# Three last stages of a graph network handed over by pairs of row blocks

## What was changed

`output_phase`, the second graph layer and `edge_phase` get loops written out over 13 pairs of blocks. A class `RowNorm` takes the layer norm by groups of blocks (two in the first two stages, 13 in the last) with `bn_stats` and `bn_aggr`. Inside the output loop each pair is normalised, turned, projected with the second layer's weight and scaled into `z`; `z` and three tile buffers outlive the stage, and the first three tiles are requested from there. Rows are divided one pair ahead, with six row buffers in place of two. A new `second_phase` takes the place of `gcn_phase` there: three tile buffers, three accumulators, and per pair the layer norm, the turn and the projections that yield `h`, `dst` and `src`; the edge stage's first three row blocks are requested from it. `edge_phase` then begins with its loop; its end divides and adds block by block and normalises and stores in two halves. `gcn_phase` remains for layer 0.

```diff
+TILE_BUFS = 3
+ACC_BUFS = 3
+O_BUFS = 6
...
+class RowNorm:
...
+    def moments_of(self, nc, link, x, t):
+        v, last = nc.vector, self.blocks(t)[-1]
+        for i in self.blocks(t):
+            ins = v.bn_stats(self.stats[:, i, :], x[:, i, :])
+        link(ins)
+        for i in self.blocks(t):
+            ins = v.bn_aggr(self.moments[:, i, :], self.stats[:, i, :])
+        link(ins)
+        var = self.moments[:, self.blocks(t)[0]:last + 1, 1:2].rearrange("p i a -> p (i a)")
+        v.tensor_scalar(self.columns(self.var, t), var, EPS, None, ALU.add).then_inc(self.var_ready, 1)
+
+    def root(self, nc, act, t):
+        act.wait_ge(self.var_ready, t + 1)
+        nc.scalar.activation(self.columns(self.rstd, t), self.columns(self.var, t), ACT.Sqrt).then_inc(self.root_ready, 1)
+
+    def scale(self, nc, dve, link, x, t):
+        dve.wait_ge(self.root_ready, t + 1)
+        inverse_root(nc, link, self.columns(self.rstd, t), self.columns(self.tmp, t), self.columns(self.var, t))
+        for i in self.blocks(t):
+            ins = nc.vector.tensor_scalar(x[:, i, :], x[:, i, :], self.moments[:, i, 0:1], self.rstd[:, i:i + 1],
+                                          ALU.subtract, ALU.mult)
+        ins.then_inc(self.normed, 1)
...
+class Second:
...
+        self.w = mem.sb("g2w", [P, F])
+        self.z = mem.sb("g2z", [P, BLOCKS, F])
+        self.tile = [mem.sb(f"g2tile{b}", [P, BLOCKS, P]) for b in range(TILE_BUFS)]
+        self.w_loaded, self.loaded = mem.sem("g2w_loaded"), mem.sems("g2loaded", TILE_BUFS)
+
+    def load(self, sp, adj_t, i):
+        b = i % TILE_BUFS
+        sp.dma_start(self.tile[b][:, :, :].rearrange("p j q -> p (j q)"), adj_t[i].rearrange("p j q -> p (j q)")
+                     ).then_inc(self.loaded[b], LOAD)
...
+class Edge:
...
+        self.h = mem.sb("e_h", [P, BLOCKS, F])
+        self.dst = mem.sb("e_dst", [P, NP])
+        self.src = mem.sb("e_src", [P, BLOCKS])
+        self.nat = [mem.sb(f"e_nat{b}", [P, NP]) for b in range(EDGE_LOADS)]
+        self.w_loaded, self.loaded = mem.sem("e_w_loaded"), mem.sems("e_loaded", EDGE_LOADS)
+
+    def load(self, sp, adj, i):
+        b = i % EDGE_LOADS
...
+def output_phase(nc, keep, wo, o_rows, adj_t, w2, second):
...
         @block.sync
         def _(sp):
             sp.dma_start(w[:, :, :].rearrange("p c h -> p (c h)"), wo).then_inc(w_loaded, LOAD)
...
+            for i in range(BLOCKS):
+                if i >= O_BUFS:
+                    sp.wait_ge(turned, i - O_BUFS + 1)
+                sp.dma_start(o[i % O_BUFS][:, :, :], rows[i]).then_inc(loaded[i % O_BUFS], LOAD)
+                if i == O_BUFS - 1:
+                    sp.dma_start(second.w[:, :], w2).then_inc(second.w_loaded, LOAD)
+                    for b in range(TILE_BUFS):
+                        second.load(sp, adj_t, b)
 
         @block.tensor
         def _(pe):
+            def turn_x(t):
+                pe.wait_ge(norm.normed, t + 1)
+                if t:
+                    pe.wait_ge(x_copied, t)
+                for b in range(2):
+                    ins = nc.tensor.transpose(x_bank[:, P * b:P * (b + 1)], x[:, 2 * t + b, :], keep.ident[:, :])
+                ins.then_inc(x_turned, 1)
+
+            def project(t):
+                pe.wait_ge(x_copied, t + 1)
+                if t:
+                    pe.wait_ge(z_ready, t)
+                for b in range(2):
+                    ins = nc.tensor.matmul(xw_bank[:, F * b:F * (b + 1)], x_t[t % 2][:, P * b:P * (b + 1)],
+                                           second.w[:, :], start=True, stop=True)
+                ins.then_inc(xw_done, 1)
+
             pe.wait_ge(w_loaded, LOAD)
             for h in range(HEADS):
                 ins = nc.tensor.transpose(ps[:, P * h:P * (h + 1)], w[:, :, h], keep.ident[:, :])
             ins.then_inc(w_turned, 1)
             pe.wait_ge(w_copied, 1)
...
+            pe.wait_ge(second.w_loaded, LOAD)
+            for t in range(pairs):
+                for i in (2 * t, 2 * t + 1):
+                    pe.wait_ge(scaled, i + 1)
+                    if i >= 2:
+                        pe.wait_ge(copied, i - 1)
                     for h in range(HEADS):
...
+                        at = QCOLS * (i % 2) + P * h
+                        ins = nc.tensor.transpose(ps[:, at:at + P], o[i % O_BUFS][:, h, :], keep.ident[:, :])
+                    ins.then_inc(turned, 1)
+                for i in (2 * t, 2 * t + 1):
+                    pe.wait_ge(copied, i + 1)
+                    if i >= 2:
+                        pe.wait_ge(added, i - 1)
+                    at = BANK * (4 + i % 2)
                     for h in range(HEADS):
...
+                        ins = nc.tensor.matmul(ps[:, at:at + F], o_t[i % 2][:, h, :], w_t[:, h, :],
                                                start=h == 0, stop=h == HEADS - 1)
...
+                    ins.then_inc(projected, 1)
+                if t >= 1:
+                    turn_x(t - 1)
+                if t >= 2:
+                    project(t - 2)
+            turn_x(pairs - 1)
+            project(pairs - 2)
+            project(pairs - 1)
 
         @block.scalar
         def _(act):
...
+            def copy_x(t):
+                act.wait_ge(x_turned, t + 1)
+                if t >= 2:
+                    act.wait_ge(xw_done, t - 1)
+                nc.scalar.activation(x_t[t % 2][:, :], x_bank, ACT.Copy).then_inc(x_copied, 1)
+
+            for t in range(pairs):
+                for i in (2 * t, 2 * t + 1):
+                    act.wait_ge(turned, i + 1)
+                    if i >= 2:
+                        act.wait_ge(projected, i - 1)
+                    nc.scalar.activation(o_t[i % 2][:, :, :].rearrange("p h r -> p (h r)"),
+                                         ps[:, QCOLS * (i % 2):QCOLS * (i % 2 + 1)], ACT.Copy).then_inc(copied, 1)
+                if t >= 1:
+                    copy_x(t - 1)
+                norm.root(nc, act, t)
+            copy_x(pairs - 1)
 
         @block.vector
         def _(dve):
             v = nc.vector
+            link = Chain(dve, chain)
+
+            def divide(i):
+                row = o[i % O_BUFS]
+                dve.wait_ge(loaded[i % O_BUFS], (i // O_BUFS + 1) * LOAD)
+                v.reciprocal(inv[i % 2][:, :], row[:, HEADS, :]).then_inc(inverted, 1)
+                dve.wait_ge(inverted, i + 1)
+                v.tensor_tensor(row[:, 0:HEADS, :], row[:, 0:HEADS, :],
+                                inv[i % 2][:, :].unsqueeze(1).to_broadcast([P, HEADS, P]), ALU.mult).then_inc(scaled, 1)
+
+            def scale_z(t):
+                dve.wait_ge(xw_done, t + 1)
+                v.tensor_tensor(second.z[:, 2 * t:2 * t + 2, :], xw_bank.rearrange("p (i f) -> p i f", f=F),
+                                bcast(keep.deg2[:, 2 * t:2 * t + 2], F), ALU.mult).then_inc(z_ready, 1)
+
             dve.wait_ge(w_turned, 1)
             v.tensor_copy(w_t[:, :, :].rearrange("p h f -> p (h f)"), ps[:, 0:QCOLS]).then_inc(w_copied, 1)
...
+def second_phase(nc, keep, adj_t, adj, w3, second, edge):
+
...
+        @block.sync
+        def _(sp):
+            sp.dma_start(edge.w[:, :], w3).then_inc(edge.w_loaded, LOAD)
+            for i in range(TILE_BUFS, BLOCKS):
+                sp.wait_ge(acc_ready, i - TILE_BUFS + 1)
+                second.load(sp, adj_t, i)
+            for b in range(EDGE_LOADS):
+                edge.load(sp, adj, b)
+
+        @block.tensor
+        def _(pe):
+            def turn_x(t):
+                pe.wait_ge(norm.normed, t + 1)
+                if t:
+                    pe.wait_ge(x_copied, t)
+                for b in range(2):
+                    ins = nc.tensor.transpose(x_bank[:, P * b:P * (b + 1)], x[:, 2 * t + b, :], keep.ident[:, :])
+                ins.then_inc(x_turned, 1)
+
+            def project(t):
+                pe.wait_ge(x_copied, t + 1)
+                if t:
+                    pe.wait_ge(h_copied, 2 * t)
+                for b in range(2):
+                    nc.tensor.matmul(h_bank[:, F * b:F * (b + 1)], x_t[t % 2][:, P * b:P * (b + 1)], edge.w_t[:, :],
+                                     start=True, stop=True)
+                nc.tensor.matmul(dst_bank, edge.by_dst[:, :], x_t[t % 2][:, :], start=True, stop=True).then_inc(h_done, 1)
+
+            for i in range(BLOCKS):
+                b, t = i % TILE_BUFS, i // 2
+                pe.wait_ge(second.loaded[b], (i // TILE_BUFS + 1) * LOAD)
+                if i >= ACC_BUFS:
+                    pe.wait_ge(added, i - ACC_BUFS + 1)
+                for j in range(BLOCKS):
+                    ins = nc.tensor.matmul(acc[i % ACC_BUFS], second.tile[b][:, j, :], second.z[:, j, :],
+                                           start=j == 0, stop=j == BLOCKS - 1)
+                ins.then_inc(acc_ready, 1)
+                if i == 0:
+                    pe.wait_ge(edge.w_loaded, LOAD)
```

(180 more changed lines are left out.)

150 lines of the change are left out of this document (34 added, 116 removed).

## What the kernel has to compute

```python
# layer 1: attention; its last step
out = out.reshape(n, h * d)            # h = 8, each row of values divided by its softmax sum
x = layernorm(x + out @ Wo.T)
# layer 2
a_hat = adj + eye
d = rsqrt(sum(a_hat, -1))
x = layernorm(x + relu((a_hat * d[:, None] * d[None, :]) @ x @ W + b))
# layer 3
H = x @ weight.T
alpha_src, alpha_dst = sum(H * att_src[0], -1), sum(H * att_dst[0], -1)
C = alpha_src[None, :] + alpha_dst[:, None]
Tau = adj.T * exp(maximum(0.2 * C, C))
Z = adj.T * (Tau / sum(Tau, 1, keepdims=True)) @ H
x = layernorm(x + Z)
```

## Where the time went without the edit

| | us or share |
|---|---|
| median of the runs | 11505.47 |
| the profiled execution's own time | 11497.9 |
| its span | 11496.1 |
| TensorE (PE) busy | 10376.2 (90%) |
| VectorE (DVE) busy | 9955.6 (87%) |
| ScalarE (ACT) busy | 10348.3 (90%) |
| GpSimd (POOL) busy | 8142.1 (71%) |
| mean granted TensorE clock | 0.972 |

### Profiler output for the unedited kernel

How to read it: one execution, slowest core, us unless ns; L and a number is a source line. 1 busy time by engine, 2 the same in 40 slices (tenths; PEclk the granted TensorE clock), 3 DMA queues, 4 the chain that set the end, 5 groups by cost and what they waited for, 6 DMA issues and landing times. The chain is left out here.

```text
span 11496.1 us, 371057 instructions
## 1 busy us (share of the span) xinstructions
PE 10376.2 (90%) x138570; PEld 5332.6 (46%) x138570; DVE 9955.6 (87%) x10280; ACT 10348.3 (90%) x8546; POOL 8142.1 (71%) x4114
## 2 busy tenths in 40 slices
PE   4749999999999999999799999999999999999877
PEld 4614555555445555554344444444444444444473
DVE  7348999999989999999799999999899999999738
ACT  3149999999999999999899999999999999999705
POOL 0007888888878888888688888888788888888500
PEclk7979999999999999999899999999999999999988
DMA  8694444444444444443533333333433333333344
GB/s 327 223 255 66 62 62 62 62 61 61 79 76 61 61 61 61 62 62 56 93 54 55 55 54 54 54 54 55 92 55 55 55 55 55 54 55 54 67 173 161
DMA packets 505792, 943.18 MB, mean 82 GB/s; under 512 B 100727, under 2 KB 453374, under 8 KB 454686
## 3 DMA queue, kind: packets, MB, share of 16 engines
q1 hardware_dynamic: 505724, 942.28, 42.3%
HBM read 799.88 MB, written 142.00 MB: 82 GB/s over the span
## 5 line engine op out<-in xcount | busy, mean ns | idle before, releaser
L1058 DVE SCALAR_TENSOR_TENSOR a_probs<-ps,a_adj 128x768 f32<-128x768 f32 (+1 forms) x9216 | 8973.6, 1019 | 781.5 <-PE ps L948 661.7
L1033 POOL TENSOR_TENSOR a_pool_probs<-a_pool_probs,a_adj 128x768 f32<-128x768 f32 (+1 forms) x4096 | 8125.6, 1984 | 1862.1 <-ACT a_pool_probs L1008 1862.1
L1013 ACT ACTIVATE a_probs<-a_probs 128x1536 f32<-128x1536 f32 (+3 forms) x4096 | 8212.0, 2005 | 14.1 <-DVE a_probs L1058 13.8
L948 PE MATMUL ps<-a_q,a_k 34*128 34x384 f32 (+1 forms) x26624 | 4455.3, 406 | 654.4 <-ACT a_pool_probs L1008 369.5
L1008 ACT ACTIVATE a_pool_probs<-ps 128x768 f32<-128x768 f32 (+1 forms) x4096 | 4491.8, 1097 | 33.2 <-PE ps L948 33.1
L968 PE MATMUL ps<-a_probs,a_v 128*9 128x192 f32 (+1 forms) x73728 | 4011.4, 340 | 0.0
L948 PEld LDWEIGHTS ps<-a_q,a_k 34*128 34x128 f32 x26624 | 2176.8, 185 | 3186.7 <-ACT a_pool_probs L1008 1191.3
L968 PEld LDWEIGHTS ps<-a_probs,a_v 128*9 128x9 f32 x73728 | 1944.6, 91 | 1278.2 <-issue 123.6
L968 PE MATMUL ps<-a_pool_probs,a_v 128*9 128x192 f32 (+1 forms) x32768 | 2217.5, 342 | 2.2 <-POOL a_pool_probs L1033 2.2
L968 PEld LDWEIGHTS ps<-a_pool_probs,a_v 128*9 128x9 f32 x32768 | 486.9, 88 | 987.7 <-issue 981.7
L127 ACT ACTIVATE g_rstd<-g_stat 128x26 f32<-128x26 f32 x2 | 0.5, 225 | 433.3 <-DVE g_stat L118 433.3
(11 more groups left out here) (181 smaller groups left out, 2070.0 us busy)
## 6 DMA issues: line engine op xcount, KB each, us to landing
a_k<-k_parts SPq DMA_DIRECT2D x2048, 208.0 KB
a_v<-v_ext SPq DMA_DIRECT2D x512, 117.0 KB, 3.4
adj_t<-tr SPq DMA_DIRECT2D x26, 1664.0 KB, 6.4
g0tile<-adj_t SPq DMA_DIRECT2D x26, 1664.0 KB, 6.8
g2tile<-adj_t SPq DMA_DIRECT2D x26, 1664.0 KB, 7.0
nat<-in_adj SPq DMA_DIRECT2D x25, 1663.5 KB, 9.9
e_nat<-in_adj SPq DMA_DIRECT2D x25, 1663.5 KB, 6.9
a_q<-q_parts SPq DMA_DIRECT2D x2048, 12.0 KB
```

The costliest lines, as they stand in the source:

```text
L948: ins = nc.tensor.matmul(ps[:, place + bank:place + bank + half], k_tile[b][row:row + SCORE_ROWS, P * j:P * (j + 1)].bitcast(F32R), q_tile ...
L1013: nc.scalar.activation(sums, sums, ACT.Exp, scale=2.0).then_inc(sums_exped, 1)
L1033: nc.gpsimd.tensor_tensor(flat(k), flat(k), adj_c[:, j, :], ALU.mult).then_inc(multiplied, 1)
L1058: v.scalar_tensor_tensor(out=halves(flat(k)), in0=score(j), scalar=SCALE / 2, in1=halves(adj_c[:, j, :]), op0=ALU.mult, op1=ALU.add).then_ ...
```

## Expected

It took TensorE as the output loop's longest worker, though not its only limit, as it waits for VectorE's divisions. Savings of 103 us less 10 for filling and draining gave 93 us, hence 11412 us, range 11375 to 11455.

## Measured

Change in run time: -1.1%.

The changed kernel takes 11373.78 us (median of four runs, 11372.24 to 11377.4) against 11498.9 us for the kernel before, run beside it: a ratio of 0.9892, 95% interval 0.9879 to 0.9904. That range was taken from 11505.47 us and so stood for a gain of 50 to 130 us; the gain lies inside it, and the time falls just outside because the kernel before came out 6.6 us lower in these runs. The profiled execution spans 11371.2 us; before it was 11496.1 us.

A forecast was written before the change was run, and what follows sets the result against it.

The forecast's parts named there:

- the output loop: Loop ending attention: most of TensorE's 49.5 us of waits for divided rows go, about 15 us of work enters, 28 us saved.
- The second layer's loop: Second layer's matmuls: tiles loaded ahead remove 19.0 us of waits, turns and projections put in about as much, so zero.
- The edge tail: End of the edge stage: 3.63 us passes over everything traded for 26 small instructions each, 3 us saved.
- Filling and draining: Deduction for filling and draining the pairs of blocks: 10 us taken off the 103 us sum.
- the terms for the norms and openings: Stretches behind the two loops: 15 and 20 us saved before the second layer's tiles, 16 and 21 us before the edge loop.
- The norm and opening of the second layer: Between output loop and first tile: norm leaves some 15 us, the 22 us opening about 20 us; 35 us together.
- its norm with the edge opening: Between the second layer's matmuls and the edge loop: layer norm gives back 16 us, opening saves 21 us; 37 us together.
- The feared way to a slower end: Small norm instructions hold up 26 pairs by some 8 us each, over 200 us more, about 11620 us; slower: chance 0.03.

## Review

### Why the prediction was right in kind and too small

**The cause of the gain.** Three things make up the 125 us, and the first is the largest. Rows divided one pair ahead, so that TensorE does not wait for VectorE's divisions and runs at its full clock: done alone in the old kernel, that took 63 us off (11499.99 to 11436.77 us), and undone alone in the changed kernel it cost 75 us. The handovers and the tail behind the first tile: they took 472.5 us before and 421.6 us after, and with the old output stage put back they still took 419.1 us, so these 51 us stand on their own. The layer norm, turns and projection moved into the output loop are worth the small rest: with dividing ahead alone the way from the first turn of Wo to the first tile took 127.2 us (84.1 us of loop, 43.1 us of norm and opening), in the changed kernel 120.0 us. By the traces the three are 68, 51 and 7 us.

**The step that failed: the output loop, 28 us forecast, 41.8 measured.** It was priced by TensorE: waits of 49.5 us that mostly go, 15 us of work that enters, and turns and projections left at the 105.0 us that they take at a granted clock of 0.80, about 9 us of TensorE for each of the 13 pairs. The prediction named that clock and then used it as if it were fixed. It is not: those waits were what held it down. In the changed loop the clock is 1.00 from the second pair on and the same instructions take 78.3 us, a gain of 26.7 us that no term held. Not all of it reaches the loop: TensorE, with everything that entered, is now busy for about 6.3 us of a pair and not 9 (69.90 us in eleven pairs), and VectorE sets the pace at 7.84 us. Thirteen times the 1.2 us between 9 and 7.84 is about 15 us, close to the 13.8 us that the loop gained beyond its forecast. That this is the clock and not the order of VectorE's work is shown by extra turns placed in the waits of the old kernel: the waits remained waits, the clock rose to 1.00, the work shrank to 77.3 us, the loop from 154.2 to 129.1 us and the kernel by 18 us.

The Trainium skill tells of this in "TensorE: Matmul & The Clock Gate", section "HAM oscillation — how this bites in real kernels": where each round's compute is followed by a wait, the array falls back to the low clock in every round, and the remedy is to restructure the loop. The traces agree, with 0.80 in the old loop and 1.00 once the waits were gone or filled.

**A second error with the other sign hid part of this.** TensorE's waits did not mostly go. Of 49.5 us, 27.0 came back in other places: 16.6 us before the projections and 10.4 us at the start. The first follows ScalarE's order: the square root of a pair's norm stands ahead of its copies of the next pair's turned rows, so these wait until VectorE has the variance. This wait fills time that TensorE has to spare, for VectorE is full: it is busy for 79.16 of 86.00 us, and its own waits in the changed output stage are 3.5 us for ScalarE's roots, 0.27 us a pair, and 10.7 us for projections, all of these in the first and the last pair:

```profile
L1284 DVE TENSOR_TENSOR x<-ps,x 128x128 f32<-128x128 f32 x26 | 6.5, 284 | 10.7 <-PE ps L1224 10.7
...
L105 DVE RECIPROCAL wo_rstd<-wo_rstd 128x2 f32<-128x2 f32 x13 | 2.2, 166 | 3.5 <-ACT wo_rstd L171 3.5
```

The second is a wait for the next layer's weight, which was requested behind six blocks of rows and is awaited before the first turn; the old loop waited 3.4 us there, so 7 us are new. No run changed either order. What the norm inside the loop costs shows in the pairs: one takes 5.83 us with dividing ahead alone and 7.84 us with everything, as the projections of the fourth and the last pair, nine pairs apart, show:

```profile
10867.24 3.84 PE L1224 MATMUL ps<-wo_t,o_t 128*128 128x128 f32 x32 [1.26 <-ACT o_t L1248]
...
10937.83 3.84 PE L1224 MATMUL ps<-wo_t,o_t 128*128 128x128 f32 x32 [1.46 <-ACT o_t L1248]
```

Dividing ahead without the norm brought the loop from 154.2 to 84.1 us; with everything in it the loop takes 112.4 us. These 28 us bought a norm and an opening that cost 43.1 us behind that loop and leave 7.6 us now, a net gain of 7 us.

**The second layer's loop: zero forecast, 7.1 us measured.** The forecast let 19.0 us of waits go and as much work enter. The waits went (to 1.3 us), but 4.0 of the 19.0 lie ahead of the first tile, so this loop lost 15.0 us of them. What enters is less: a pair takes 12.71 us from start to start, of which the matmuls of its two tiles are 11.61 us, so turns and projections put in 1.1 us a pair.

```profile
11001.76 11.78 PE L1350 MATMUL ps<-g2z,g2tile 128*128 128x128 f32 x104
11013.37 0.38 PE L1332 MATMUL ps<-ident,x 128*128 128x128 f32 x2
...
11014.47 11.78 PE L1350 MATMUL ps<-g2z,g2tile 128*128 128x128 f32 x104
```

Over the loop they take 9.5 us beside the tiles' matmuls (165.7 less 156.2), and these got 1.5 us shorter (157.7 to 156.2), which leaves the 7 us.

**The edge tail: 3 us forecast, 8.2 measured.** The small instructions were overpriced. These are VectorE's groups for the layer norm in the tail of the changed kernel:

```profile
L177 DVE TENSOR_SCALAR x<-x,e_moments,e_rstd 128x128 f32<-128x128 f32 x26 | 6.8, 341 | 0.1
L161 DVE BATCH_NORM_STATS2 e_stats<-x 128x6 f32<-128x128 f32 x26 | 5.2, 277 | 0.1
L164 DVE BATCH_NORM_AGGREGATE e_moments<-e_stats 128x2 f32<-128x6 f32 x26 | 1.9, 151 | 0.1
...
L167 DVE TENSOR_SCALAR e_var<-e_moments 128x13 f32<-128x13 f32 x2 | 0.3, 174 | 0.1
```

26 statistics and 26 aggregations take 5.2 and 1.9 us; they replace three passes of 3.62 us, a sum, a square and a sum. The scaling subtracts the mean and multiplies in one: 26 pieces, 6.8 us in all, replace two passes of 3.62 us. The store behind the last scaling fell from 8.7 to 6.1 us, as half of `x` had left before. The Trainium skill, "VectorE: DVE Perf Modes", section "The TRN2 errata — SBUF-src ops pay a fixed extra latency per instruction", says that an instruction that reads SBUF pays a fixed cost, so that many small tiles pay it often. The trace agrees, with 0.17 us for an instruction on 13 columns, where the same share of a 3.62 us pass over 3328 columns is 0.014 us; in this tail that price was more than made good, since 13.9 us of small instructions replace five passes.

**Filling and draining: 10 us forecast, none to be added.** What follows the last pair took 7.6 us in the output stage, and in the second layer it is part of the 17.7 us before the edge loop; the terms for the norms and openings, measured at 33.6 and 35.7 us against 35 and 37, hold it already. With that the 32 us between 93 and 125 are told: 13.8 in the output loop, 7.1 in the second layer's loop, 5.2 in the edge tail and these 10, less some 4 in smaller terms.

**What held.** The norm and opening of the second layer gave 33.6 us (35 forecast), its norm with the edge opening 35.7 us (37), and the edge loop, which the change leaves alone, stayed at 201.5 us. The feared way to a slower end, small norm instructions holding up every pair by 8 us, is far off: the norm and all that came with it lengthen a pair of the output loop by about 2 us beside dividing ahead alone. But the order counts: with the division put back behind the norm the output loop grew to 185.2 us, 31 us longer than in the old kernel.

### What to carry to other kernels

Where the profile shows a mixed TensorE clock, as 0.80 here, a wait can cost twice, once as idle time (49.5 us here) and once in the work beside it (26.7 us here). Price that work at the clock that the new order will have, from a stretch without waits, and then ask which engine sets the pace. Before moving work into a loop, look for the engine that will then be full: here dividing one pair ahead gave 63 us, and the norm and opening inside the loop, where they fill VectorE, about 7 more. A request or a wait placed ahead of a loop for something that only its third round needs can hold up the first: here it waited 10.4 us, where the old loop waited 3.4.

### What the chip showed that was not expected

In the same loop the low clock can lie on different instructions. In the kernel before, it lay on the second block's turns and a part of the projections: the projections of a pair took 4.2 to 5.8 us and a pair about 11.7 us. With the old output stage put back into the changed kernel it lay on the turns in pair after pair (1.97 us for eight of them, against 1.1 at full speed), the projections took 3.74 us, and a pair 10.2 us. First two projections of the kernel before, then a pair of the other:

```profile
10848.83 5.69 PE L1118 MATMUL ps<-wo_t,o_t 128*128 128x128 f32 x32
10861.02 4.76 PE L1118 MATMUL ps<-wo_t,o_t 128*128 128x128 f32 x32
```

```profile
10857.69 1.97 PE L1190 MATMUL ps<-ident,o_rows 128*128 128x128 f32 x8 [2.83 <-DVE o_rows L1222]
...
10861.32 3.74 PE L1197 MATMUL ps<-wo_t,o_t 128*128 128x128 f32 x32
10867.88 1.97 PE L1190 MATMUL ps<-ident,o_rows 128*128 128x128 f32 x8 [2.82 <-DVE o_rows L1222]
```

That is about 1.5 us for each of 13 pairs: the loop took 136.1 us where it had taken 154.2. So what the low clock costs the old loop, 25 us by one trace, holds for the execution that was profiled and can be less in another. The runs of that kernel lie between 11432.72 and 11451.55 us and those of the kernel before between 11487.87 and 11508.58 us, while those of the changed one, whose loop keeps the full clock, lie between 11372.24 and 11377.4 us. That the spread comes from where the low clock falls is possible but not shown, as only one execution of each was profiled; and a clock of 0.75 in the loop did not bring it by itself, for with the division put back in the changed kernel the runs lie between 11445.59 and 11453.25 us.
